# Feed-forward reordered by products, odd hidden chunks as max(z, -b1) on VectorE, bias rows loaded whole

**Profiler page.** One profiled execution on the slowest core, in us unless ns is written; L12 is line 12 of the kernel. 1 busy time (PEld: TensorE's weight loads), 2 busy tenths in 40 slices (PEclk: granted clock), 3 DMA queues, 4 the chain that ended last, 5 costly groups with the idle time before them and its releaser, 6 DMA issues.

```text
span 92.1 us, 1095 instructions; the slowest of 8 cores (89.3 to 92.1 us)
## 1 busy us (share of the span) xinstructions
PE 79.2 (86%) x368; PEld 60.5 (66%) x368; DVE 56.1 (61%) x114; ACT 47.1 (51%) x77; POOL 38.4 (42%) x54
## 2 busy tenths in 40 slices
PE   5899999997999999997979995299859999989900
PEld 5623444434789799876847883199758788979900
DVE  0000098875899917996773679920754469996460
ACT  0420005585809969988746996200120999705220
POOL 2000038979449286004171535800480355525530
PEclk9999999999999999999999999855699999999995
DMA  1987899999400960930007800000009600001531
GB/s 17 275 166 134 150 208 173 354 420 345 182 4 0 138 97 6 175 47 4 0 0 109 123 0 0 0 7 0 0 4 137 91 0 0 0 7 75 217 107 57
DMA packets 4712, 8.81 MB, mean 96 GB/s; under 512 B 353, under 2 KB 3041, under 8 KB 4706
## 3 DMA queue, kind: packets, MB, share of 16 engines
q1 hardware_dynamic: 2304, 6.29, 23.4%
q0 software_dynamic: 2112, 2.10, 15.7%
q10 hardware_dynamic: 290, 0.34, 2.6%
HBM read 5.59 MB, written 1.05 MB: 72 GB/s over the span
## 4 chain that ended last, share of the span: by engine, by line
PE 33%; DMA 16%; ACT 13%; issue 12%; POOL 11%; DVE 9%; SPq 2%; POOLq 1%; DVEq 0%; ACTq 0%
PE ps L234 29%; DMA w<-w_t 16%; ACT h_full L486 6%; POOL k_tok L729 5%; DVE h_lo L646 3%; ACT h_hi L485 3%; PE ps L318 2%; POOL h_lo L762 2%; POOL qk_pre L717 2%; DVE xs L629 2%; SPq L206 2%; PE ps L288 2%; ACT x_hi L473 1%; ACT w1q L428 1%; ACT q_t L461 1%
## 5 line engine op out<-in xcount | busy, mean ns | idle before, releaser
L234 PE MATMUL ps<-w2q,h_hi 128*128 128x256 f32 x64 | 17.9, 312 | 4.8 <-POOL h_lo L762 2.5
L234 PEld LDWEIGHTS ps<-w2q,h_hi 128*128 128x128 f32 x64 | 13.6, 212 | 5.9 <-POOL h_lo L762 2.9
L234 PE MATMUL ps<-w2q,h_lo 128*128 128x256 f32 x64 | 17.4, 304 | 0.0
L717 POOL TENSOR_TENSOR qk_pre<-qk_pre,qk_max 128x512 f32<-128x512 f32 x8 | 8.5, 1064 | 14.7 <-DVE qk_max L550 14.7
L646 DVE TENSOR_TENSOR h_lo<-h_full,h_hi 128x512 fp32r<-128x512 f32 x10 | 11.0, 1105 | 4.7 <-ACT h_full L486 4.5
L234 PEld LDWEIGHTS ps<-w2q,h_lo 128*128 128x128 f32 x64 | 13.6, 212 | 0.1
L545 DVE TENSOR_TENSOR qk_pre<-ps,bqk_rows 128x512 f32<-128x512 f32 x8 | 5.5, 688 | 12.6 <-PE ps L234 12.6
L762 POOL TENSOR_TENSOR h_lo<-h_full,h_hi 128x512 fp32r<-128x512 f32 x6 | 8.4, 1404 | 8.0 <-DVE h_hi L642 8.0
L486 ACT ACTIVATE h_full<-ps,const_cols 128x512 f32<-128x512 f32 x16 | 10.7, 718 | 0.9 <-POOL h_lo L762 0.9
L421 ACT ACTIVATE qk_exp<-qk_pre 128x512 f32<-128x512 f32 x8 | 4.9, 624 | 11.8 <-POOL qk_pre L717 11.7
L234 PE MATMUL ps<-x_hi,w1q 128*128 128x512 f32 x32 | 10.0, 401 | 0.7 <-ACT x_hi L473 0.7
(11 more groups left out here) (73 smaller groups left out, 138.0 us busy)
## 6 DMA issues: line engine op xcount, KB each, us to landing
w<-w_t SPq DMA_DIRECT2D x4, 512.0 KB, 14.7
xs<-bo_b_rows POOLq DMA_DIRECT2D x4, 512.0 KB, 5.5
xs<-x SPq DMA_DIRECT2D x2, 512.0 KB, 14.5
lead_sb<-lead SPq DMA_DIRECT2D x2, 384.0 KB, 4.8
xt_second<-x_second SPq DMA_DIRECT2D x1, 512.0 KB, 11.4
wvo<-wvo_t SPq DMA_DIRECT2D x1, 512.0 KB, 14.9
out<-xs SPq DMA_DIRECT2D x1, 512.0 KB, 2.8
out<-xs SPq DMA_DIRECT2D x4, 128.0 KB, 1.9
```

Source lines behind the costliest of these rows:

```text
L234: return nc.tensor.matmul(dst, lhs, rhs, start=start, stop=stop)
L717: nc.gpsimd.tensor_tensor(heads(qk_pre[:, j, :]), heads(qk_pre[:, j, :]), qk_max[:, j, :].unsqueeze(2).to_broadcast([P, 2 * HEADS, HD]), A ...
```

**Old kernel.**

| what | before |
|---|---|
| median of 3 runs | 93.54 us (93.36 to 93.84) |
| the profiled execution's own time | 93.93 us |
| its span on the slowest core (core 4) | 92.1 us |
| spans of the 8 cores | 89.3 to 92.1 us |
| mean granted clock of the 8 cores | 0.951 to 0.996 |
| busy: PE, DVE, ACT, POOL | 79.2, 56.1, 47.1, 38.4 us |
| first product with W1 starts | 47.29 us |
| last product with W2 starts | 87.17 us, 0.28 us long |

**Task.**

```python
q, k, v = (heads(x @ W.T + b) for W, b in ((Wq, bq), (Wk, bk), (Wv, bv)))
qk, kk = exp(q - max(q)), exp(k - max(k))          # max over the 16 of a head
y = (qk @ (kk.T @ v)) / (qk @ sum(kk) + 1e-6)       # linear attention
x = layernorm(x + y @ Wo.T + bo)
Wq1, Wq2 = ternary(W1), ternary(W2)                 # clip(round(W / (mean|W| + 1e-5)), -1, 1)
h = relu(x @ Wq1.T + b1)                            # 256 -> 1024
out = layernorm(x + h @ Wq2.T + b2)                 # 1024 -> 256
```

**Modification.**

- The bias rows of q and k (bqk) and of bo, b2 come from memory as 128 equal rows, on the queue of SP; before, bqk was one row, spread by a product with ones and a copy of ScalarE. The warm-up is 8 products and not 5.
- ScalarE's order at the start: the four exponentials of batch 0, then the first weight sum. TensorE does k_total(1) ahead of g_half(1, 0) and kv_product(0), and x1_transpose(0) ahead of the second half of o_product(1).
- Feed-forward: W1 of both batches, then W2 of both. Even chunks: ScalarE makes h_hi and h_full, GpSimd the low part. Odd chunks: VectorE reads the bank twice and keeps max(z, -b1), which is relu(z + b1) - b1, as high and low part.
- The b1 of the odd chunks is put through W2 once, by eight products of its high and low parts spread over 128 columns, and added to b2's rows.

```diff
-WARM_UP = 5
+WARM_UP = 8
...
-        h_full = sb("h_full", [P, NH, S])
+        h_full = qk_pre
...
             for c in range(ND):
                 load(lead_sb[:, c, :], lead[:, c, :], s_lead[c])
+            load(bqk_rows[:, :], bqk, s_w["bqk"])
             load(xt_rest[:, :, :], x_rest, s_xt_rest)
...
+            load(const_cols[:, :], consts, s_w["consts"])
             load(wvo[:, :, :, :], wvo_t, s_w["wvo"])
+            load(bo_b2_rows[:, :, :], bo_b2, s_w["bo_b2"])
...
                             if n >= NH:
-                                pe.wait_ge(h_ready, n - NH + 1)
+                                freed = hlo_ready[1] if unbiased(f) else h_ready
+                                pe.wait_ge(freed, chunks_before(*divmod(n - NH, NF)) + 1)
...
+            def b1_through_w2():
+
+                pe.wait_ge(b1_set, 3)
+                pe.wait_ge(w_quant, 4)
+                pe.wait_ge(x1lo_ready, ND)
+                for i in range(NF // 2):
+                    for part in (b1_hi, b1_lo):
+                        last = mm(ps[:, B1W2, 0:D], part[:, i, :], w2q[:, 2 * i + 1, :],
+                                  i == 0 and part is b1_hi, i == NF // 2 - 1 and part is b1_lo)
+                last.then_inc(b1w2_done, 1)
...
-            pe.wait_ge(s_w["bqk"], 16)
-            mm(ps[:, BIAS, :], ones[0:1, :], bqk_row[:, :], True, True).then_inc(bias_done, 1)
...
             g_half(0, 1)
+            k_total(1)
             g_half(1, 0)
             kv_product(0)
-            k_total(1)
             g_half(1, 1)
...
-            o_product(1)
+            o_product(1, 0)
             x1_transpose(0)
+            o_product(1, 1)
             ffn1(0, (0, 1))
-            for f in range(2, NF):
+            for f in range(2, NF - 2):
                 ffn1(0, (f,))
-            for chunks in (range(NF - 2), range(NF - 2, NF)):
-                ffn2(0, 0, chunks)
-                ffn2(0, 1, chunks)
             x1_transpose(1)
-            ffn2(0, 2)
+            for f in range(NF - 2, NF):
+                ffn1(0, (f,))
+            b1_through_w2()
             ffn1(1, (0, 1))
             for f in range(2, NF):
                 ffn1(1, (f,))
-            ffn2(0, NJ - 1)
-            for j in range(NJ):
-                ffn2(1, j)
+            for b in range(NB):
+                for j in range(NJ):
+                    ffn2(b, j)
...
-            act.wait_ge(bias_done, 1)
-            nc.scalar.copy(bqk_rows[:, :], ps[:, BIAS, :]).then_inc(bias_ready, 1)
-            exp_tile(0, 0)
-            exp_tile(0, 1)
+            for j in range(NJ):
+                exp_tile(0, j)
             sums(0, 0)
...
             def h_parts(b, f):
                 n = NF * b + f
-                dve.wait_ge(h_ready, n + 1)
-                if high_by_dve(b, f):
-                    nc.vector.tensor_copy(h_hi[b][:, f, :], h_full[:, n % NH, :]).then_inc(hhi_copied, 1)
-                if not low_by_pool(b, f):
-                    if high_by_dve(b, f):
-                        dve.wait_ge(hhi_copied, up_to(high_by_dve, 1, b, f, NF))
-                    nc.vector.tensor_tensor(h_lo[b][:, f, :], h_full[:, n % NH, :], h_hi[b][:, f, :].bitcast(F32),
-                                            ALU.subtract).then_inc(hlo_ready[0], 1)
+                i = chunks_before(b, f)
+                if i == 0:
+                    dve.wait_ge(b1_set, 1)
+                dve.wait_ge(f1_done, n + 1)
+                bank, low = ps[:, F1[n % NH], :], b1_neg[:, f:f + 1]
+                nc.vector.tensor_scalar(h_hi[b][:, f, :], bank, low, None, ALU.max).then_inc(hhi_kept, 1)
+                dve.wait_ge(hhi_kept, i + 1)
+                nc.vector.scalar_tensor_tensor(h_lo[b][:, f, :], bank, low, h_hi[b][:, f, :].bitcast(F32),
+                                               ALU.max, ALU.subtract).then_inc(hlo_ready[1], 1)
+
+            def b2_row():
+                dve.wait_ge(s_w["bo_b2"], 16)
+                dve.wait_ge(b1w2_done, 1)
+                nc.vector.tensor_tensor(bo_b2_rows[:, 1, :], ps[:, B1W2, 0:D], bo_b2_rows[:, 1, :], ALU.add).then_inc(b2_ready, 1)
```

More of the change, by code:

```diff
@@ L53, in attention_ffn_block @@
         w2q = sb("w2q", [P, NF, D], F32R)
-        bqk_row = sb("bqk_row", [1, 2 * D])
         bqk_rows = sb("bqk_rows", [P, 2 * D])
@@ L61, in attention_ffn_block @@
         b1_col = const_cols[:, P + HEADS + ND:P + HEADS + ND + NF]
+        b1_neg = sb("b1_neg", [P, NF])
+        b1_hi = sb("b1_hi", [P, NF // 2, P], F32R)
+        b1_lo = sb("b1_lo", [P, NF // 2, P], F32R)
         ones = sb("ones", [P, P])
@@ L98, in attention_ffn_block @@
         qk_sum = sb("qk_sum", [P, NJ, D])
-        h_full = sb("h_full", [P, NH, S])
+        h_full = qk_pre
         ps = ctx.enter_context(nc.psum_tensor("ps", [P, 8, 512], F32))
-        WARM, BIAS = 6, 7
+        WARM = 6
         QK = [(0, 1, 2, 3), (4, 5, 6, 7)]
@@ L113, in attention_ffn_block @@
         F2 = (0, 1, 6, 7)
+        B1W2 = 0
         s_lead = [sem(f"s_lead{c}") for c in range(ND)]
@@ L123, in attention_ffn_block @@
         const_set = sem("const_set")
-        bias_done = sem("bias_done")
-        bias_ready = sem("bias_ready")
         w_abs = sem("w_abs")
@@ L165, in attention_ffn_block @@
         h_ready = sem("h_ready")
-        hhi_copied = sem("hhi_copied")
-        hlo_ready = [sem("hlo_ready_dve"), sem("hlo_ready_pool")]
+        hhi_kept = sem("hhi_kept")
+        hlo_ready = [sem("hlo_ready_pool"), sem("hlo_ready_dve")]
+        b1_set = sem("b1_set")
+        b1w2_done = sem("b1w2_done")
+        b2_ready = sem("b2_ready")
         f2_done = sem("f2_done")
@@ L181, in halves, with unbiased, chunks_before @@
             return ap.rearrange("p (c d) -> p c d", c=2)
-        def high_by_dve(b, f):
+        def unbiased(f):
             return f % 2
[L187 to L193, removed]
+        def chunks_before(b, f):
+            return NF // 2 * b + f // 2
         def w_part(w, i, half):
@@ L243, in qk_part @@
             def qk_part(b, j, c):
-                if b == 1 and j == NJ - 1 and c == 0:
-                    pe.wait_ge(bias_ready, 1)
                 part = mm(ps[:, QK[b][j], :], x_cols(b, j, c), lead_sb[:, c, 0:2 * D], c == 0, c == ND - 1)
@@ L291, in q_transpose, with o_product @@
                             last.then_inc(qt_done, 1)
-            def o_product(b):
+            def o_product(b, t):
                 pe.wait_ge(m_ready, ND * b + ND)
                 pe.wait_ge(qt_ready, ND * b + ND)
-                for j in range(NJ):
+                for j in (2 * t, 2 * t + 1):
                     for c in range(ND):
-                        last = mm(ps[:, O[b][j // 2], (j % 2) * D:(j % 2 + 1) * D],
+                        last = mm(ps[:, O[b][t], (j % 2) * D:(j % 2 + 1) * D],
                                   q_t[b][:, c, j * P:(j + 1) * P], m[b][:, c, :], c == 0, c == ND - 1)
-                    if j % 2 == 1:
-                        last.then_inc(o_done, 1)
+                last.then_inc(o_done, 1)
             def weight_total(i):
@@ L341, in ffn1, with ffn2 @@
                             last.then_inc(f1_done, 1)
-            def ffn2(b, j, chunks=range(NF)):
+            def b1_through_w2():
[7 more added lines that the diff above has]
+                last.then_inc(b1w2_done, 1)
+            def ffn2(b, j):
                 if b == 0:
-                    pe.wait_ge(w_quant, 4)
-                    pe.wait_ge(x1lo_ready, j + 1)
+                    if j == 0:
+                        pe.wait_ge(b2_ready, 1)
+                    pe.wait_ge(x1lo_ready, ND * NB)
                 else:
                     pe.wait_ge(r2_done, j + 1)
-                for f in chunks:
+                for f in range(NF):
                     if j == 0:
-                        pe.wait_ge(hlo_ready[low_by_pool(b, f)], up_to(low_by_pool, low_by_pool(b, f), b, f, NF))
+                        pe.wait_ge(hlo_ready[unbiased(f)], chunks_before(b, f) + 1)
                     for part in (h_hi, h_lo):
@@ L355, in ffn2 @@
                                   f == 0 and part is h_hi, f == NF - 1 and part is h_lo)
-                if chunks[-1] == NF - 1:
-                    last.then_inc(f2_done, 1)
+                last.then_inc(f2_done, 1)
             pe.wait_ge(const_set, 1)
@@ L392, in _ @@
             kv_product(1)
-            o_product(0)
+            o_product(0, 0)
+            o_product(0, 1)
             q_transpose(1)
             m_product(1)
-            o_product(1)
+            o_product(1, 0)
             x1_transpose(0)
+            o_product(1, 1)
             ffn1(0, (0, 1))
-            for f in range(2, NF):
+            for f in range(2, NF - 2):
                 ffn1(0, (f,))
-            for chunks in (range(NF - 2), range(NF - 2, NF)):
-                ffn2(0, 0, chunks)
-                ffn2(0, 1, chunks)
             x1_transpose(1)
-            ffn2(0, 2)
+            for f in range(NF - 2, NF):
+                ffn1(0, (f,))
```

(110 more changed lines are left out.)

**Effect.** New time over old: 0.943, so faster.

| what | before | after |
|---|---|---|
| median time | 93.69 us (93.36 to 94.06, 4 runs) | 88.4 us (87.85 to 92.35, 4 runs) |
| profiled execution's own time | 93.93 us | 87.92 us |
| its span, slowest core | 92.1 us (core 4) | 86.1 us (core 7) |
| spans of the 8 cores | 89.3 to 92.1 us | 85.3 to 86.1 us |
| first product with W1 starts: slowest core, median of 8 | 47.29, 47.1 us | 49.43, 49.2 us |

The time falls to 0.943 of before, 95% interval 0.928 to 0.958.

A forecast was written before the change was run, and what follows sets the result against it. The prediction took the feed-forward to be bound by TensorE and what feeds it: 31.0 + 0.9 + 2.5 = 34.4 us against 40.2. With 0.4 us gained at the start, 93.54 - 5.8 - 0.4 = 87.3 us, range 85.2 to 89.6.

The forecast's parts named there:

- the whole loss: Feed-forward before: 9 us beyond 31.0 us of products, put on W2's waits for low parts of h and the low clock after.
- The feed-forward without waits: Feed-forward products at full speed: W1 15.0 us, W2 15.1, batch 1's transpose about 0.9, added b1 products 0.9.
- Waits in W1: W1 products: VectorE frees an odd chunk's bank only after two PSUM passes, about 1.4 us; some 2.5 us of waits expected.
- The start: Ahead of the feed-forward: bias product and ScalarE's copy go, exponentials freed, against k_total(1) earlier and bias loads; 0.4 us gain.
- worst case: W1 and k_total(1): odd chunks hold TensorE over 1 us, clock falls, k_total(1) costs 2 us; 94.5 us, slower given 0.03.
- The total: Whole kernel: 93.54 us less 5.8 in the feed-forward and 0.4 at the start, tail unchanged, gives 87.3 us.
- Its third part: Ahead of the feed-forward, in the case for a slower kernel: the order at k_total(1) costs 2 us.

**Why the total was right though two of its terms were not.**

**Main cause.** The kernel got faster because the products with W1 of both batches now stand ahead of all products with W2. On the slowest core the stretch from the first product with W1 to the end of the last with W2 went from 40.2 to 32.1 us. With that order and the old way of making h it took 32.0 us, on the same chip where the kernel after took 32.1; with the old order and the new way of making h, 34.5. Before, TensorE waited 4.8 us in this stretch (3.4 for low parts of h, 1.4 for x1's), and its granted clock was 0.71 in the mean from 55 to 65 us, around and behind the longest wait; after, it did not wait and had 1.00 throughout. The forecast put the whole loss on low parts of h and the clock behind them; that 1.4 us of the waits were for x1's low part, it did not see. TensorE: Matmul & The Clock Gate (What's actually happening) of the Trainium skill states that the clock gate follows how busy the array has recently been; by that rule, the trace agrees: the 0.71 stands beside the waits, the longest of them 1.89 us up to 59.95 us, and in the gapless stretch the clock never falls.

**The feed-forward without waits: right.** The forecast counted 15.0 us of W1, 15.1 of W2, 0.9 of transposes and 0.9 for b1, 31.9 us. Measured, with whatever waits there were: 32.1.

**Waits in W1: the step that missed.** "With statistics and normalisation in between I expect some 2.5 us of waits in W1." There were none in TensorE's products. VectorE's two passes over PSUM took 0.75 us each, 1.5 a chunk, about as forecast. But a bank that one chunk has filled is needed again only three chunks later, 3 x 0.915 = 2.7 us (3.6 where the transposes of x1 stand between), and that was enough also where statistics came between, though once only just. On core 7 VectorE's last pass over chunk 3 of batch 0, late behind statistics and normalisation, ended at 56.94 us, and chunk 7, which takes the same bank, began at 57.00; one weight load waited 0.29 us:

```profile
56.19 0.75 DVE L649 SCALAR_TENSOR_TENSOR h_lo<-ps,b_neg,h_hi 128x512 fp32r<-128x512 f32 x1
```

```profile
56.99 0.30 PEld L240 LDWEIGHTS ps<-x_hi,w1q 128*128 128x128 f32 x2 [0.29 <-DVE h_lo L649]
```

So 34.4 us forecast, 32.1 measured.

**The start: wrong in sign.** "I count 0.4 us of gain." The first tile of q and k did come 2.3 us earlier (10.92 to 8.67, medians), and k_tok's last sum ended 2.7 us earlier (27.9, not 30.6, on the slowest cores). But the first product with W1 came 2.1 us later. The forecast named the cause, k_total(1) (the sum over k of batch 1) ahead of two groups of products, and priced it far too low, at less than the gain of the start in its sum and at 2 us in its worst case: with only that line put back the cores at full clock ended 4.3 us earlier (81.35 against 85.65 us, medians). About 2.8 us of it is the products that could have run in the 2.91 us wait (1.9 for g_half(1, 0), 0.9 for kv_product(0), by their rows); the rest is for the most part the clock behind the wait, 3.17 us for eight passes that take 1.89.

**The total.** 87.3 us forecast, 88.4 measured, in the range; 6.2 us less were forecast, the median time fell by 5.3 and the slowest core's span in the profiled executions by 6.0. That it came so near is luck, since two errors cancel: the feed-forward gave 8.0 us where 5.8 were counted, the part ahead of it cost 2.1 us where 0.4 were to be gained.

**The other side.** The forecast's worst case had VectorE's passes slowed by GpSimd and waits of over 1 us at every odd chunk. Reading PSUM, the passes took 0.74 to 0.75 us each, beside a busy GpSimd too, and TensorE did not wait for a bank. Its third part, a loss at k_total(1), is the one that came.

**What to carry to other kernels.**

Where a consumer reads what was just made, put independent work of the other batch between them before making the producer cheaper: the order alone was worth 7.0 us, the cheaper producer alone 4.5, both together no more than the order. Price a reduction that moves ahead of ready products by the wait and by the clock behind it; here one line cost 4.3 us of an 88 us kernel on cores at full clock. And when a part is undone for an experiment, look at the new waits first: three of the kernels tried here had one that came from where a small operation or a DMA issue was put, and in one of them the length of the stretch fitted a theory for the wrong reason.

**What the runs showed of the hardware.**

- VectorE's passes that read PSUM did not feel GpSimd. The groups of the page by form, after and then before: mean ns of one.

```profile
L649 DVE SCALAR_TENSOR_TENSOR h_lo<-ps,b_neg,h_hi 128x512 fp32r<-128x512 f32 x8 | 6.0, 751 | 0.3
L647 DVE TENSOR_SCALAR h_hi<-ps,b_neg 128x512 fp32r<-128x512 f32 x8 | 6.0, 746 | 0.7 <-PE ps L240 0.6
```

```profile
L646 DVE TENSOR_TENSOR h_lo<-h_full,h_hi 128x512 fp32r<-128x512 f32 x10 | 11.0, 1105 | 4.7 <-ACT h_full L486 4.5
```

  The low part that VectorE made from memory took from 0.68 to 1.79 us before. SBUF — State Buffer (Who interferes with whom) of the Trainium skill states that a VectorE instruction with two inputs in SBUF contends with a GpSimd instruction that reads SBUF, and one with at most one such input, outside the modes that use two ports, does not. The trace agrees. In a kernel with the old order of the feed-forward, an operation of VectorE on 128 x 2 elements, with both inputs in SBUF, stood 4.13 us beside GpSimd's gapless passes and ended as the fourth of them began; before, with the passes apart, it took 0.15 us.
- The passes over the lead (the first products of a core, those of q and k) took 0.85 us before and 0.43 after while both traces show a granted clock of 1.00 at the start. So the granted clock does not tell of the start here; the spacing of the passes does.
- With k_total(1) alone put back, four cores held a granted 0.81 from about 10 us to the end (W1's passes 0.262 us apart, not 0.228) and two pairs of cores beside them, (0, 1) and (4, 5), kept 0.99 to 1.00: spans of 90.1 to 90.4 and 80.6 to 81.5 us in one execution. TensorE: Matmul & The Clock Gate (Seeing it yourself) of the Trainium skill states that a peak-current limit takes a whole die to 13/16 of the clock once three of its cores run dense products. 0.81 agrees; that it took half of each die, cores 2, 3, 6 and 7, does not.
- The new kernel met this clock more often than the old one, and most of the gain is gone where it does. On the chip of the times at the head, cores were at a mean granted clock under 0.9 in 1 of 4 executions of the kernel after (92.35 us), where before took 93.36 to 94.06. On a second chip it was 2 of 3 of after (93.06 and 93.34 us) and none of 5 of before (93.65 to 95.44 us). On a third chip it was 1 of 9 of before and 4 of 4 of the kernel with k_total(1) put back (92.18 to 92.56 us). What brings it about was not tried.
